# Masked and cross attention with the values as stationary operand, a transposed output and row sums folded on GpSimd

## The diff under test

Masked and cross attention get a function of their own. The values are the stationary operand: for each head 32 columns, 16 of values and 16 of zeros, in a column tile of their own, with the 128 transposed probabilities of the head moving; two units accumulate into the same 32 rows, one into the upper and one into the lower half. The output comes out transposed, so Wo's rows are reordered on the host. The column of ones goes: GpSimd folds each unit's exponentials in halves and then in quarters, VectorE sums the quarters and takes the reciprocals, GpSimd spreads them over 16 dimensions, TensorE transposes them and ScalarE copies them to SBUF. VectorE then multiplies and writes the stationary operand of the output product. The reciprocals and the product go into the values' bank, and the PSUM bank in which the output was transposed and multiplied before becomes a fourth score bank. TensorE's program takes transposes and values two units at a time. An exponential waits for the fold of the unit four earlier, since it overwrites its buffer.

```diff
@@ -921,6 +921,481 @@
+def context_attention_phase(nc, st, io, ident, name, kind, weights, following):
+    biased = kind == "masked"
+    mean, rstd = st.mean[st.now], st.rstd[st.now]
+    mean_next, rstd_next = st.mean[st.now ^ 1], st.rstd[st.now ^ 1]
+    prepared = ([("xT", c) for c in range(CH)] + [("cT", c) for c in range(CH)]
+                + [("qT", c) for c in range(CH)] + [("kT", c) for c in range(CH)]
+                + [("v", i) for i in range(G // 2)])
+    STEPS = UNITS + 10
+    KB = 4
+    SL = 4
...
+        v = sb("v", [P, G, CH, UH, 3 * HD])
+        sc = sb("sc", [P, SL, UH, S])
+        mx = sb("mx", [P, SL, UH])
+        pT = sb("pT", [P, SL, UH * S])
+        folded = sb("folded", [P, 2, UH, S // 2])
+        quarter = sb("quarter", [P, 2, H, S // 4])
+        sums = sb("sums", [P, 2, H])
+        rs = sb("rs", [P, 2, H])
+        one = sb("one", [P, 1])
+        rs_wide = sb("rs_wide", [P, 2, CH, P])
+        rsT = sb("rsT", [P, 2, D])
+        oT = sb("oT", [P, 2, CH, P])
...
+        wide = Ring(ctx, nc, f"{name}_wide", 4, list(range(UNITS)) + prepared, skipped=UNITS)
+        turned = Ring(ctx, nc, f"{name}_turned", 2, list(range(UNITS)))
+        out = Ring(ctx, nc, f"{name}_out", 2, list(range(G)))
...
+            pool.memset(v[:, :, :, :, HD:2 * HD], 0.0).then_inc(const_ready.sem, 1)
+            pool.memset(one[:, :], 1.0).then_inc(const_ready.sem, 1)
...
+            def fold_halves(r, u):
+                pool.wait_ge(wide.drained(u), wide.full(r, u))
+                if u % 2 == 0:
+                    pool.wait_ge(quarter_ready.sem, quarter_ready.at(r, u // 2))
+                one = sc[:, u % SL, :, :]
+                pool.tensor_tensor(folded[:, u % 2, :, :], one[:, :, 0:S // 2], one[:, :, S // 2:S], ALU.add).then_inc(fold_ready.sem, 1)
+            def fold_quarters(r, u):
+                t, c = u // 4, u % 4 // 2
+                pool.wait_ge(fold_ready.sem, fold_ready.at(r, u + 1))
+                pool.wait_ge(rs_ready.sem, rs_ready.at(r, t - 1))
+                both = folded[:, :, :, :].rearrange("p i j k -> p (i j) k")
+                pool.tensor_tensor(quarter[:, t % 2, c * HH:(c + 1) * HH, :], both[:, :, 0:S // 4], both[:, :, S // 4:S // 2],
+                                   ALU.add).then_inc(quarter_ready.sem, 1)
+            def spread_recips(r, t):
+                pool.wait_ge(const_ready.sem, const_total)
+                pool.wait_ge(rs_ready.sem, rs_ready.at(r, t + 1))
+                pool.wait_ge(rsT_filled.sem, rsT_filled.at(r, t - 1))
+                pool.tensor_tensor(rs_wide[:, t % 2, :, :].rearrange("p c (n d) -> p (c n) d", d=HD),
+                                   bc(rs[:, t % 2, :, None], [P, H, HD]), bc(one[:, :, None], [P, H, HD]), ALU.mult).then_inc(spread_ready.sem, 1)
+            def attend(r, more):
+                for s in range(STEPS):
+                    if s % 2 == 0 and 2 <= s <= 2 * KB:
+                        late_keys(r, KB + s // 2 - 1)
+                    if 0 <= s - 1 < UNITS:
+                        fold_halves(r, s - 1)
+                        if (s - 1) % 2 == 1:
+                            fold_quarters(r, s - 1)
+                    if s >= 8 and (s - 8) % 4 == 0 and (s - 8) // 4 < G:
+                        spread_recips(r, (s - 8) // 4)
+                    if more and 0 <= s - 9 < G:
+                        add_bias(r, s - 9)
+                    if more and 0 <= s - 19 < KB:
+                        early_keys(r, s - 19)
+                    if s >= 13 and (s - 13) % 4 == 0 and (s - 13) // 4 < G:
+                        rows.store(pool, r, (s - 13) // 4)
+                rows.store_stats(pool, r)
...
+            def turn(r, u):
+                pe.wait_ge(wide.drained(u), wide.full(r, u))
+                pe.wait_ge(turned.drained(u), turned.free(r, u))
+                for h in range(UH):
+                    mm = pe.transpose(turned.bank(u)[:, h * P:(h + 1) * P], sc[:, u % SL, h, :], ident[:, :])
+                mm.then_inc(turned.filled(u), 1)
+            def values(r, u):
+                t, c, half = u // 4, u % 4 // 2, u % 2
+                pe.wait_ge(turned.drained(u), turned.full(r, u))
+                if u % 4 == 0:
+                    pe.wait_ge(out.drained(t), out.free(r, t))
+                    wait_copied(r - 1, [("v", t // 2)])
+                for j in range(UH):
+                    mm = pe.matmul(out.bank(t)[j * 2 * HD:(j + 1) * 2 * HD, c * P:(c + 1) * P],
+                                   v[:, t, c, j, half * HD:half * HD + 2 * HD], pT[:, u % SL, j * P:(j + 1) * P],
+                                   start=(half == 0), stop=(half == 1), skip_group_check=True)
+                if u % 4 == 3:
+                    mm.then_inc(out.filled(t), 1)
+            def turn_recips(r, t):
+                pe.wait_ge(spread_ready.sem, spread_ready.at(r, t + 1))
+                for c in range(CH):
+                    mm = pe.transpose(out.bank(t)[:, D + c * P:D + (c + 1) * P], rs_wide[:, t % 2, c, :], ident[:, :])
+                mm.then_inc(rsT_filled.sem, 1)
+            def output_product(r, t):
+                pe.wait_ge(oT_ready.sem, oT_ready.at(r, t + 1))
+                for k in range(CH):
+                    mm = pe.matmul(out.bank(t)[:, 0:D], oT[:, t % 2, k, :], wo[:, k, :], start=(k == 0), stop=(k == CH - 1),
+                                   skip_group_check=True)
+                mm.then_inc(y_filled.sem, 1)
+            def attend(r, more):
+                if biased:
+                    pe.wait_ge(mask_ready.sem, mask_ready.at(r - 1, 2))
+                wait_copied(r - 1, [("qT", c) for c in range(CH)])
+                for s in range(STEPS):
+                    if s >= UNITS and more:
+                        prepare(r, s - UNITS)
+                    if s % 2 == 0:
+                        if s < UNITS:
+                            scores_pair(r, s)
+                        for u in (s - 3, s - 2):
+                            if 0 <= u < UNITS:
+                                turn(r, u)
+                        for u in (s - 5, s - 4):
+                            if 0 <= u < UNITS:
+                                values(r, u)
+                    if s >= 9 and (s - 9) % 4 == 0 and (s - 9) // 4 < G:
+                        turn_recips(r, (s - 9) // 4)
+                    if s >= 11 and (s - 11) % 4 == 0 and (s - 11) // 4 < G:
+                        output_product(r, (s - 11) // 4)
...
+                if not biased and part in (3, 4):
+                    i = part - 3
+                    act.wait_ge(out.filled(2 * i + 1), out.full(r, 2 * i + 1))
+                    act.wait_ge(wide.filled(("v", i)), wide.full(r, ("v", i)))
+                    for half in range(2):
+                        heads = wide.bank(("v", i))[:, :].rearrange("p (a i j d) -> p a i j d", a=2 * CH, i=2, j=UH)[:, :, half]
+                        done = act.copy(v[:, 2 * i:2 * i + 2, :, :, half * 2 * HD:half * 2 * HD + HD].rearrange("p t c j d -> p (t c) j d"), heads)
+                    done.then_inc(wide.drained(("v", i)), 1)
+            def keep_recips(r, t):
+                act.wait_ge(rsT_filled.sem, rsT_filled.at(r, t + 1))
+                act.wait_ge(oT_ready.sem, oT_ready.at(r, t - 1))
+                act.copy(rsT[:, t % 2, :], out.bank(t)[:, D:2 * D]).then_inc(rsT_ready.sem, 1)
+            def exponentials(r, u):
+                act.wait_ge(mx_ready.sem, mx_ready.at(r, u + 1))
+                last, turn = (u - SL, r) if u >= SL else (UNITS - SL + u, r - 1)
+                act.wait_ge(turned.filled(last), turned.full(turn, last))
+                act.wait_ge(fold_ready.sem, fold_ready.at(turn, last + 1))
+                for h in range(UH):
+                    ex = act.activation(sc[:, u % SL, h, :], wide.bank(u)[:, h * S:(h + 1) * S], ACT.Exp,
+                                        bias=mx[:, u % SL, h:h + 1])
+                ex.then_inc(wide.drained(u), 1)
+            def attend(r, more):
+                for s in range(STEPS):
+                    if s >= 10 and (s - 10) % 4 == 0 and (s - 10) // 4 < G:
+                        keep_recips(r, (s - 10) // 4)
+                    if s < UNITS:
+                        exponentials(r, s)
+                    elif more:
+                        prepare(r, s - UNITS)
+                    u = s - 2
+                    if u % 2 == 0 and 0 <= u < UNITS:
+                        act.wait_ge(turned.filled(u), turned.full(r, u))
+                        act.copy(pT[:, u % SL, :], turned.bank(u)[:, :]).then_inc(turned.drained(u), 1)
...
+            def row_max(r, u):
+                last, turn = (u - SL, r) if u >= SL else (UNITS - SL + u, r - 1)
+                dve.wait_ge(wide.filled(u), wide.full(r, u))
+                dve.wait_ge(wide.drained(last), wide.full(turn, last))
+                dve.tensor_reduce(mx[:, u % SL, :], wide.bank(u)[:, :].rearrange("p (h k) -> p h k", h=UH), AX.X, ALU.max,
```

(43 more changed lines are left out.)

217 lines of the change are left out of this document (added).

## The computation

```
xn = layernorm(x);  q = xn Wq (+ bq);  k = ctx Wk (+ bk);  v = ctx Wv (+ bv)
p  = softmax(q k^T / 4, masked keys filled)          # per head, 128 x 128
x  = x + concat_heads(p v) Wo (+ bo)
```

## Where the time went without the edit

| | before |
|---|---|
| median of three runs | 3298.64 us |
| the profiled execution's own time | 3302.73 us |
| its span in the profile | 3300.5 us |
| TensorE matmul busy | 2701.9 us (82%) |
| TensorE weight load busy | 1851.4 us (56%) |
| VectorE busy | 1633.5 us (49%) |
| ScalarE busy | 1022.8 us (31%) |
| GpSimd busy | 901.2 us (27%) |
| mean granted TensorE clock | 0.879 of full |
| masked: first to last value matmul starts | 634.2 to 1056.1 us |
| cross: first to last exponential starts | 2240.9 to 2659.3 us |

### One profiled run, no edit

The page is one execution under the profiler, slowest core; times in us unless marked ns, Lnnn a source line. Parts: engine busy times, 40 slices in busy tenths (PEclk is TensorE's granted clock), DMA queues, the critical chain, the costliest instruction groups (busy, mean ns, idle before and its releaser), DMA issues. The chain is left out here.

```text
span 3300.5 us, 48907 instructions
## 1 busy us (share of the span) xinstructions
PE 2701.9 (82%) x15158; PEld 1851.4 (56%) x15167; DVE 1633.5 (49%) x3642; ACT 1022.8 (31%) x2340; POOL 901.2 (27%) x943
## 2 busy tenths in 40 slices
PE   3999999889897456898888888878989870299998
PEld 1555555667676233566666656546767660166665
DVE  3666566445455888444555544543445434122222
ACT  0222222335353344232332222214545420022222
POOL 2433444222221233222322211122121203422222
PEclk9999999899998778788887779988999965599999
DMA  3000000100000000100000000000000064222222
GB/s 95 1 0 0 0 0 0 54 14 7 14 7 17 0 0 0 34 0 0 0 0 0 0 13 0 0 10 11 6 13 8 5 184 174 74 46 45 45 46 35
DMA packets 69207, 79.29 MB, mean 24 GB/s; under 512 B 7456, under 2 KB 64032, under 8 KB 69152
## 3 DMA queue, kind: packets, MB, share of 16 engines
q1 hardware_dynamic: 49088, 54.27, 5.4%
q0 software_dynamic: 13296, 17.77, 3.3%
q10 hardware_dynamic: 6768, 6.56, 0.6%
HBM read 47.11 MB, written 31.46 MB: 24 GB/s over the span
## 5 line engine op out<-in xcount | busy, mean ns | idle before, releaser
L501 POOL TENSOR_TENSOR self_kbd<-self_kT,weights_even 128x1280 f32<-128x1280 f32 x64 | 184.1, 2894 | 114.1 <-ACT self_kT L745 95.5
L2152 POOL DMA_INDIRECT out<-tile_result,tile_home x71 | 110.5, 1557 | 324.8 <-DVE tile_result L2254 319.8
L1310 POOL TENSOR_TENSOR perf_f<-perf_f,perf_floor 128x512 f32<-128x512 f32 x128 | 132.9, 1038 | 225.0 <-ACT perf_f L1482 225.0
L773 ACT ACTIVATE mask_sc<-mask_wide_bank,mask_mx 128x128 f32<-128x128 f32 x512 | 146.9, 385 | 120.5 <-DVE mask_mx L894 120.5
L773 ACT ACTIVATE cross_sc<-cross_wide_bank,cross_mx 128x128 f32<-128x128 f32 x512 | 146.8, 384 | 85.8 <-DVE cross_mx L894 85.7
L1374 PE MATMUL perf_wide_bank<-weights_odd,perf_qk 128*128 128x512 f32 x256 | 165.7, 748 | 3.0 <-DVE perf_f L1543 2.3
L2229 DVE TENSOR_TENSOR tile_y<-tile_silu,tile_up_bank 128x512 f32<-128x512 f32 x71 | 48.9, 688 | 229.3 <-PE tile_up_bank L2177 229.3
L1482 ACT ACTIVATE perf_f<-perf_f 128x512 f32<-128x512 f32 x128 | 80.6, 630 | 234.3 <-DVE perf_f L1543 234.3
L2177 PE MATMUL tile_gate_bank<-moe_w,tile_xT 128*128 x284 | 135.0, 598 | 0.3 <-issue 0.3
L1539 DVE TENSOR_REDUCE perf_mx<-perf_wide_bank 128x8 f32<-128x512 f32 x128 | 87.9, 686 | 94.1 <-PE perf_wide_bank L1374 92.5
L2193 PE MATMUL tile_res_bank<-moe_w,tile_yT 128*128 x568 | 134.2, 380 | 0.0
(11 more groups left out here) (347 smaller groups left out, 6207.1 us busy)
## 6 DMA issues: line engine op xcount, KB each, us to landing
slot_x<-moe_unused SPq DMA_DIRECT2D x1, 9159.0 KB, 45.0
tile_rows<-slot_x SPq DMA_DIRECT2D x71, 129.0 KB, 2.0
moe_w<-in_moe_w SPq DMA_DIRECT2D x8, 1024.0 KB, 14.2
stream<-in_x SPq DMA_DIRECT2D x4, 1024.0 KB, 14.8
mask_cin<-in_ctx SPq DMA_DIRECT2D x8, 512.0 KB, 3.9
cross_cin<-in_ctx SPq DMA_DIRECT2D x8, 512.0 KB, 3.8
out<-stream ACTq DMA_DIRECT2D x1, 4096.0 KB, 21.4
moe_w<-in_moe_w SPq DMA_DIRECT2D x8, 512.0 KB, 12.3
```

The lines of the kernel that those rows point to most:

```text
L501: pool.tensor_tensor(kbd[:, j % KB, :, :], bc(kT[:, c, t, :][:, None, :], [P, KH, KC]), table, ALU.mult).then_inc(ready.sem, 1)
L773: ex = act.activation(sc[:, s % 4, h, :], wide.bank(s)[:, h * S:(h + 1) * S], ACT.Exp, bias=mx[:, s % 4, h:h + 1])
L1310: pool.tensor_tensor(flat, flat, bc(floor[:, :], [P, HH * NF]), ALU.add).then_inc(f_ready.sem, 1)
L2152: pool.indirect_dma_start(out, bass.IndirectOffsetOnAxis(home[:, t.slot:t.slot + 1], 0), res[:, t.slot, :], None, compute_op=ALU.add).then ...
```

## Expected

The prediction took TensorE to bound the kernel where the change acts. Value passes 87 us and fourth score bank 16 us made 103 us won, less 18 us given back: 3214 us, range 3140 to 3290 us.

## Timing with the edit

Faster: a run takes 2.6% less time than it did.

The changed kernel took 3206.85 us (median of four runs, 3199.8 to 3217.91) against 3298.46 us of the kernel before in the same comparison: 91.6 us less, a ratio of 0.974 with a 95% interval of 0.9713 to 0.9767. The profiled execution took 3199.8 us, its span is 3198.0 us.

What follows compares the result with a forecast made beforehand.

Steps and rivals of the forecast that it cites:

- 103 us won: In masked and cross attention: 87 us less for value passes plus 16 us less waiting through the fourth score bank.
- what is given back: 18 us of the 103 us, since other engines come close behind TensorE; GpSimd needs some 3.5 us per pair of units.
- the fourth bank: At group starts, a fourth score bank takes back part of the waits for exponentials: 1 us in 16 groups, 16 us.
- overlap of the tiles: Value passes: column tiles overlap at least by two, a unit takes 0.48 us, 0.34 us less, 87 us over 256 units.
- The prediction's other bound: Value passes: without overlap of the tiles a unit would take 0.96 us and nothing would be won.
- The strongest way to the other side: GpSimd's slower adds and in-order queue set a pair's pace at 4.5 us or more: about 3340 us; slower had chance 0.12.

## Looking back

### Why the prediction was right

The forecast was 3214 us, from 103 us won and 18 us given back; measured were 91.6 us less, 3206.85 us. In the two changed phases alone the traces show 919.7 us before and 836.8 us after, 82.9 us less, close to the 85 us of the forecast. The direction and the mechanism of the gain are right, but the gain and what is given back were both taken far too small; that the sum came out so near is luck.

**Main cause.** Four column tiles work beside one another. The values of two units take 0.58 us; with all heads written through one tile, loads still 32 columns wide, they took 1.87 us, and the two phases took 912.5 us, all but 7 us of the 82.9 us lost again (the whole time's ratio to the kernel before was 0.9987 instead of 0.974). So the narrow loads, the fourth bank and the new order of steps, which all stayed, do not carry the gain. With 128 stationary columns and no tiles the pair took 1.88 us and the ratio was 0.9942. The Trainium skill, "TensorEngine Tiling (Array Packing)", section "Key Properties", says that tiles can load and multiply in parallel; the trace agrees, 1.87 / 0.58 = 3.2 times as fast. The Trainium skill, same page, section "Theoretical Speedup", has up to 4 times for 32 columns.

**The step that was mis-sized: overlap of the tiles.** The prediction took the twofold overlap of the 64-row tiles in the scores as the measure and put a unit at 0.48 us, a gain of 0.34 us and 87 us over 256 units. A unit takes 0.29 us where it took 0.82 us; the gain is 0.53 us and 256 x 0.53 = 136 us. A lower bound from two row tiles was used as if it were the value for four column tiles. The order of the records does not matter here: with four records in a row on the same tile the pair took 0.60 us. The prediction's other bound, that without overlap a unit would take 0.96 us and nothing would be won, held: 0.93 us on one tile.

**The second mis-sized step: what is given back.** The prediction put 18 us against the engines close behind, GpSimd foremost with an estimated 3.5 us for a pair of units, and saw more only in the reverse case, at 4.5 us a pair. The load was estimated well: with a key block GpSimd needs about 3.3 us a pair (folds starting at 781.75 and 785.04), against 2.78 us on TensorE. The prediction took that for about what TensorE would need; with the overlap taken too small it could not see that GpSimd would fall behind. TensorE waits 65.5 us for the spread reciprocals. For a sequence they were ready at 786.18 and spread from 791.54 on, since GpSimd works in order and three folds, two quarter folds and a key block stood ahead. With the spread moved one step up in GpSimd's program the two phases took 767.7 us, 69 us less than in the changed kernel, and the wait was 13.9 us; with folds of a few columns they took 765.5 us. By the whole time, in which a later phase (perf) that no edit touches moves as well, the gain was 51 us (ratio 0.9585; 0.958 with the small folds). Equal results from less work and from another order show that the place in the queue took this time. Of the 69 us only 42 are idle time; in the other 27 us TensorE does the same work faster, since the granted clock in masked and cross is 0.97 and 0.94 instead of 0.92 and 0.91.

**The fourth bank.** Counted at 16 us, it was worth about 13 us in the two phases (850.3 us with three score banks) and 23 us by the whole time (ratio 0.9811). The waits for score banks fell from 51.0 to 5.6 us, while 37.1 us arose at the first transposes of the groups, which need the same exponentials.

**The sum.** 136 + 13 - 69 = 80 us, against 82.9 us measured in the two phases. The terms are not independent: with three banks the wait for the spread was only 26.6 us, and without column tiles 8.3 us. By the whole time they give 136 + 23 - 51 = 108 us against 91.6 us; there the perf phase, which the change does not touch, moves by up to 24.7 us between traces.

**The strongest way to the other side** was a GpSimd queue that slows every pair, 3340 us in all, a time that the prediction does not work out. The queue was the right place, but its condition did not arise: a fold took 0.73 us, as long as a bias add of the same size before, and no wait of ScalarE in the two phases ended with a fold. The queue cost one long wait at the head of a group and not every pair.

### What to carry to other kernels

Where a small operand is stationary in column tiles, size the overlap by the number of tiles and not by another pair of tiles in the kernel, and give the result as a range down to no overlap. When work is moved to an engine that runs in order and seems idle, look for the first thing that the critical engine needs from it and count what stands ahead of that in its program: a small operation that is ready can wait behind six others. Moving such an operation up takes no work away and brought here as much as cutting the larger ones to a few columns. Compare the stretches that the change touches, and not the whole time alone: here an untouched phase moved by up to 24.7 us.

### What was not expected of the hardware

A wait of TensorE can cost more than its length. After the 4.53 us in which it waited for the spread, scores of two units took 1.92 us instead of 1.03 us. Busy time by stretch, in the changed kernel (columns: us, then busy us of TensorE matmuls, weight loads, VectorE, ScalarE and GpSimd with counts, granted TensorE clock, DMA share, GB/s):

```profile
775.36:787.61 12.25, 10.02 (x110) 7.01 (x106) 8.81 (x17) 10.54 (x39) 10.51 (x16) 1.00 0.00 0
787.61:792.21 4.60, 0.07 (x5) 0.01 (x1) 1.60 (x3) 1.89 (x7) 4.44 (x7) 0.94 0.00 0
792.21:797.73 5.52, 5.52 (x40) 3.53 (x40) 2.56 (x6) 2.20 (x8) 3.92 (x6) 0.74 0.00 0
792.83:795.07 2.24, 2.24 (x11) 1.33 (x10) 0.00 (x0) 0.37 (x1) 2.16 (x5) 0.50 0.00 0
```

TensorE was granted the full 2.4 GHz before the wait and 0.74 of it on average in the 5.5 us after; in the 2.24 us with the slow scores it was 0.50, that is 1.2 GHz. With the spread moved up, the same scores took 1.03 us again. The kernel before had such stretches too, behind its waits at the start of a group: there scores starting at 736.53 took 1.92 us, and the granted clock from 736.13 to 740.68 was 0.68.

The column tiles overlapped whatever the order of their records: 0.58 us a pair with two records in a row on a tile, 0.60 us with four. Going from the whole array to column tiles seems to cost about 0.09 us: transposes ahead of the values took 1.02 us, and 0.93 us in the kernel whose values stayed on the whole array.
